# Order of the preparation of batch 0's state recurrence, and of batch 1's gate and centring

**Trace summary.** One profiled execution on the slowest core, in us unless ns is written; L12 is line 12 of the kernel. 1 busy time (PEld: TensorE's weight loads), 2 busy tenths in 40 slices (PEclk: granted clock), 3 DMA queues, 4 the chain that ended last, 5 costly groups with the idle time before them and its releaser, 6 DMA issues.

```text
span 102.6 us, 1887 instructions; the slowest of 8 cores (98.2 to 102.6 us)
## 1 busy us (share of the span) xinstructions
PE 87.7 (85%) x659; PEld 69.2 (67%) x659; DVE 72.6 (71%) x230; ACT 37.9 (37%) x107; POOL 42.0 (41%) x69
## 2 busy tenths in 40 slices
PE   6970529999999899999999989899768969999961
PEld 2540229997888789987787948688546747788730
DVE  5130301468788789887867779969999999659981
ACT  5000201034363443535334393456037778224200
POOL 5000004000009500000000337999999999858930
PEclk9999755579999999999999999999999999999999
DMA  2988999400000000000000000000000000000001
GB/s 65 138 34 204 250 357 279 176 2 0 6 3 0 0 0 3 0 6 0 0 0 0 0 0 6 0 0 3 0 0 0 3 6 0 0 0 6 0 0 51
DMA packets 2305, 4.11 MB, mean 40 GB/s; under 512 B 276, under 2 KB 1444, under 8 KB 2296
## 3 DMA queue, kind: packets, MB, share of 16 engines
q1 hardware_dynamic: 1728, 3.41, 11.3%
q10 hardware_dynamic: 568, 0.58, 5.9%
HBM read 3.86 MB, written 0.13 MB: 39 GB/s over the span
## 4 chain that ended last, share of the span: by engine, by line
PE 55%; DVE 24%; DMA 12%; issue 4%; SPq 1%; ACT 1%; DVEq 0%
PE bank L279 53%; DVE V L913 13%; DMA W<-w 12%; DVE ES L699 2%; SPq L261 1%; PE bank L411 1%; DVE E L248 1%; DVE XN L628 1%; DVE WXG L625 1%; DVE HI L254 1%; DVE inv L831 1%; DVE TRI L625 1%; DVE adec L625 1%; ACT HI L978 1%; DVE p L844 0%
## 5 line engine op out<-in xcount | busy, mean ns | idle before, releaser
L913 DVE TENSOR_TENSOR_SCAN V<-bank,HI 128x128 f32<-128x128 f32 x64 | 22.1, 398 | 2.6 <-PE bank L279 2.5
L254 POOL TENSOR_TENSOR HI<-V,CR 128x256 f32<-128x256 f32 x30 | 21.9, 762 | 2.0 <-DVE V L913 2.0
L279 PE MATMUL bank<-TRI,E 128*128 128x128 f32 x128 | 17.6, 280 | 1.2 <-DVE E L248 1.2
L279 PEld LDWEIGHTS bank<-TRI,E 128*128 128x128 f32 x128 | 15.9, 191 | 3.5 <-issue 1.8
L978 ACT ACTIVATE HI<-bank 128x512 f32<-128x512 f32 x16 | 9.5, 595 | 14.4 <-PE bank L279 14.4
L279 PE MATMUL bank<-Y,BITS 128*128 128x512 bf16 x32 | 9.9, 380 | 0.3 <-ACT HI L978 0.3
L1145 POOL TENSOR_SCALAR root_of<-mv 128x1 f32<-128x1 f32 x2 | 0.5, 254 | 22.5 <-DVE mv L789 22.4
L279 PE MATMUL bank<-XC,W 128*128 128x128 f32 x44 | 9.5, 301 | 0.0
L699 DVE TENSOR_REDUCE ES<-bank 128x64 f32<-128x256 f32 x16 | 6.8, 424 | 2.8 <-PE bank L279 2.5
L279 PE MATMUL bank<-RI,L 68*128 68x256 f32 x32 | 8.7, 394 | 0.0
L279 PE MATMUL bank<-idle 128*128 128x512 bf16 x21 | 7.3, 489 | 1.0 <-DVE idle L630 1.0
(11 more groups left out here) (157 smaller groups left out, 174.5 us busy)
## 6 DMA issues: line engine op xcount, KB each, us to landing
ROWS<-rows SPq DMA_DIRECT2D x1, 912.0 KB, 10.8
W<-w SPq DMA_DIRECT2D x2, 256.0 KB, 7.0
W<-w SPq DMA_DIRECT2D x1, 512.0 KB, 11.3
W<-w SPq DMA_DIRECT2D x1, 384.0 KB, 12.6
W<-w SPq DMA_DIRECT2D x1, 320.0 KB, 10.4
W<-w SPq DMA_DIRECT2D x1, 192.0 KB, 12.5
W<-w SPq DMA_DIRECT2D x1, 160.0 KB, 9.1
RI<-ind ACTq DMA_DIRECT2D x1, 136.0 KB
```

What stands on the lines that cost most here:

```text
L254: return e.tensor_tensor(HI[:, u, own].rearrange("p (g t) -> p g t", g=groups), V[:, u % NV, own].rearrange("p (g t) -> p g t", g=groups), ...
L279: return nc.tensor.matmul(o, a, b, start=start, stop=stop, **k)
L913: x = nc.vector.tensor_tensor_scan(V[:, u % NV, gs], bank[u % NBANKS][:, gs], HI[:, u, gs], 0.0, ALU.max, ALU.min)
```

**Starting point.**

| what | us |
|---|---|
| median of 3 runs | 104.38 (104.15 to 104.52) |
| the profiled execution, its own time | 104.41 |
| span of its slowest core, core 2 | 102.6 (all cores 98.2 to 102.6) |
| PE busy in the span | 87.7 (85%) |
| DVE busy | 72.6 (71%) |
| POOL busy | 42.0 (41%) |
| ACT busy | 37.9 (37%) |
| PE busy, of the 5.00 us from 60 to 65 | 4.18 |
| DVE busy, of the same | 4.48 |
| DVE busy, of the 15.00 us from 70 to 85 | 15.00 |
| PE busy, of the same | 12.07 |

**Task.**

```python
# x = x + graph attention block (4 rounds), then x = x + this block, S = 128, d_inner = 256, d_state = 16:
xr, gate = jnp.split(x @ W_in.T, 2, axis=-1)
xc = jax.nn.silu(causal_conv(xr + t_emb, W_conv) + b_conv)
xn = (xc - mu) / jnp.sqrt(var + 1e-05) * ln_g + ln_b
Bm, Cm, dt = jnp.split(xn @ W_xproj.T, 3, axis=-1)
dt = jnp.tanh(dt @ W_dt.T + b_dt) * 0.01
Ad = 1.0 + dt * -jnp.tanh(A_log)
Bd = Bm * jnp.minimum(jnp.linalg.norm(xn, axis=-1, keepdims=True), 1.0)
def step(h, inputs):
    ad, bd, xt, ct = inputs
    h = jnp.clip(h * ad[:, :, None] + bd[:, :, None] * xt[:, None, :], -10.0, 10.0)
    return (h, jnp.einsum('bd,bdh->bh', ct, h))
y = ys + D * xn
return y * jax.nn.silu(gate) @ W_out.T
```

**Modification.** On VectorE `input_weights`, `running_sums` and unit 0's outer product stand ahead of the last three operations for Y3, and `centre(1)` stands behind the first two scans. On TensorE `gate(1)` stands behind unit 0's products, `project(1)` behind the lower bound of unit 0, and 2 warm-up products stand in place of 5. On ScalarE `gates(1)` stands behind unit 0's copy.

```diff
-WARM = (8, 4, 2, 2, 5)
+WARM = (8, 4, 2, 2, 2)
...
             stay_warm(WARM[4], 1)
             turn_convolved(1)
-            gate(1)
...
                 if u == 0:
+                    gate(1)
+                    lower(0)
                     project(1)
-                    lower(0)
...
             products(0)
             first_part(0)
+            input_weights(0)
+            running_sums(0)
+            next_outer()
             left_over(0)
             second_part(0)
             all_parts(0)
-            input_weights(0)
-            running_sums(0)
-            next_outer()
             growth(0)
             output_weights(0)
             spread(1)
             moments(1)
             next_outer()
-            centre(1)
             scan(0, 0)
             scan(0, 1)
+            centre(1)
             causal(0)
...
             turned(1)
-            gates(1)
...
-            side = {0: lambda: keep_rows(0), 1: lambda: keep_weights(0), 2: lambda: step_size(1), 3: lambda: squares(1), 6: lambda: keep_rows(1), 7: lambda: keep_weights(1)}
+            side = {0: lambda: (gates(1), keep_rows(0)), 1: lambda: keep_weights(0), 2: lambda: step_size(1), 3: lambda: squares(1), 6: lambda: keep_rows(1), 7: lambda: keep_weights(1)}
```

**After the run.** The kernel now needs 0.85% more time.

The changed kernel took 105.35 us (105.0 to 105.58, 5 runs), the kernel before 104.38 us (104.15 to 104.97, 5 runs): a ratio of 1.0085, 95% interval 1.0046 to 1.0125. It is slower, by about 0.9 us. A ratio and its interval leave out the slow runs, in which the cores of one die show a lower granted clock; the medians include them. The profiled execution took 105.58 us; the span of its slowest core, core 6, is 103.8 us.

A forecast was written before the change was run, and what follows sets the result against it. The prediction took TensorE as the limit where the change acts. It summed 0 to 0.2 us from the bound product, plus 0.45, less up to 0.2, to about 0.3 us more: 104.6 us, range 103.9 to 105.2.

The forecast's parts named there:

- Y3 meets GpSimd's outer product, and unit 0's bound product comes 0 to 0.2 us later: Batch 0's Y3 on VectorE, beside GpSimd's outer product: expected at 63.6 to 63.9 us, adding 0 to 0.2 us.
- The gate out of the way lets the products start 0.6 us sooner: TensorE's queue: without batch 1's gate, 0.61 us of products, unit 0's products could start right behind the transposes.
- The projection behind the lower bound costs about 0.45 us: TensorE's queue: batch 1's projection, which filled the eviction wait before, adds about 0.45 of its 0.54 us.
- GpSimd being earlier gives up to 0.2 us back: GpSimd: its earlier work was to take up to 0.2 us off the time.
- The three warm-up products stood in a wait: TensorE: the three warm-up products taken away stood in a wait for the transposes; no separate term in the sum.
- The centring, behind two scans, takes only time in which VectorE waits: VectorE: the centring, moved behind two scans, frees it only where it was going to wait; no separate term.
- The strongest way to a faster kernel: VectorE keeps Y3's parts undelayed, Y3 at 63.1 us, 0.6 less 0.45 us saved, about 104.1 us; faster given 0.32.

**Why the prediction was 0.75 us short.**

The forecast was 104.6 us, slower by 0.2%, in a range to 105.2; measured were 105.35 us. The main cause of the 0.9 us is VectorE's new order beside GpSimd's work: with that order alone in the kernel before, the way from the inverse decay's scan to the last output grew by 1.00 of the 1.09 us that the whole change added, and with GpSimd's first outer product made to wait for Y3 the changed kernel took 104.23 us, against 104.58 us for the kernel before beside it.

The forecast also named less than its own terms give: 0 to 0.2 us from the bound product, plus 0.45, less up to 0.2 are 0.25 to 0.65 us, or 104.63 to 105.03 us, where it said 0.3 us and 104.6.

- *Y3 meets GpSimd's outer product, and unit 0's bound product comes 0 to 0.2 us later.* The meeting was foreseen, its size was not, and this is the step that failed. I put the outer product of unit 0 ahead of Y3 at its free duration of 0.74 us, and let the three parts of Y3 share GpSimd's 1.72 us, which gave Y3 at 63.6 to 63.9 us. But 1.72 us was GpSimd's operation in the state in which it is held; free, it takes 1.07 us. After the change GpSimd's operation ran first and VectorE's pair was held, 1.74 us; then the conversion was held again by GpSimd's next work, 0.71 instead of 0.22 us. Y3 came at 64.53 us and the bound product 0.82 us later than before. So TensorE was no longer the limit there: the chain of waits ran through VectorE from 61.10 to 64.55 us, and TensorE waited 0.58 and 0.62 us for it.
- *The gate out of the way lets the products start 0.6 us sooner.* They started at 2.48 us after the scan (2.44 before), as they waited 0.58 us for the held outer product. With GpSimd's outer product made to wait for Y3 they started at 1.75 us, right behind the transposes.
- *The projection behind the lower bound costs about 0.45 us.* At unit 1's first scan it cost 0.39 us in the changed kernel (1.21 us later than before, with the bound product 0.82 later) and 0.36 us when VectorE's order was put back, but in that run only 0.11 us were left at the end: VectorE's later operations met GpSimd at other moments and lost less (XN 0.71 instead of 0.98 us). A delay at that scan doesn't reach the end whole, contrary to what I assumed.
- *GpSimd being earlier gives up to 0.2 us back.* Its first outer product ended 1.50 us earlier, but two operations on it waited 1.47 us for batch 1's moments (mean and variance), which VectorE made 0.96 us later; its first weighting starts 12.86 us after the scan, before 12.59.
- *The three warm-up products stood in a wait.* Not wholly: without them the transposes start 1.47 us after the scan instead of 1.72, and the chain of waits of the kernel before ran through the five. In the changed kernel this bought nothing, as unit 0's products waited for the outer product. The granted clock from 60 to 65 us is 1.00, as before.
- *The centring, behind two scans, takes only time in which VectorE waits.* It fits: it was held too, 1.35 us against 0.95 before, and VectorE still waited 0.34 us for TensorE behind it and the scans (0.62 before).
- *The strongest way to a faster kernel: the parts undelayed, 0.6 less 0.45 us.* Its mechanism is what one wait more made, GpSimd's first outer product behind Y3, and it is worth more: the bound product 0.69 us earlier than before, unit 1's scan 0.30, the end of the core 0.78 us earlier. Of the 0.48 us gained behind that scan 0.23 are XN (0.75 instead of 0.98 us); the last 0.25 were not taken apart.

The busy times of the two kernels by stretch (PE, PEld, DVE, ACT, POOL, each with its instructions, then the granted clock, DMA share and GB/s) show part of it from afar, the changed kernel here:

```profile
60.00:65.00 5.00, 3.07 (x18) 1.90 (x18) 4.43 (x12) 2.14 (x5) 3.23 (x6) 1.00 0.01 3
```

TensorE was busy 4.18 us of this stretch before and is busy 3.07 us after, while VectorE stands at 4.43 (4.48 before). Of TensorE's 1.11 us less, 0.64 are the three warm-up products taken away; the rest is work that now falls behind 65 us. A held operation counts as busy, so that the share of VectorE doesn't show that its outer products and the conversion lost 1.49 us.

**What to carry to other kernels.**

Before an operation is moved on VectorE, look at what GpSimd starts on the same signal: an operation that makes GpSimd's input ready releases GpSimd on top of whatever stands next. Take the free duration of both from rows where the other engine is idle, and count on a loss in a chain of small dependent operations: where GpSimd's work fell beside the three parts of Y3 here, one of them was held each time, for 0.49 or 0.81 us. If the chain is urgent and GpSimd's work isn't, one wait on GpSimd for the end of the chain can be worth more than any order: here 1.87 us from scan to end against the changed kernel, and 0.78 us against the kernel before.

**What the runs showed of the hardware.**

VectorE and GpSimd hold each other up by whole operations. VectorE's pair of fp32 outer products with both inputs in SBUF took 0.74 us or 1.74 us, GpSimd's 1.07 us or 1.72 us, and never both the short time when they overlapped. Two kinds of operation that read a PSUM bank were not held: the reciprocal of a bank took 0.24 us in the middle of GpSimd's outer product before the change, as it did with GpSimd idle after it, and the scans beside GpSimd's row of outer products took 0.41 us, where all 64 of a core average 0.40. The Trainium skill, "SBUF — State Buffer", section "SBUF: two separate sides", states this as an exclusive lock on a port pair, held for the whole instruction by whichever starts first of a GpSimd operation and a VectorE operation in a two-port mode or with two SBUF inputs (the latter only against a GpSimd operation that reads SBUF). The durations agree with a lock for the whole instruction; the recorded starts don't follow "whichever starts first".

Before the change GpSimd's outer product is recorded at 62.15 us and VectorE's at 62.20, and GpSimd's was held; after it they stand at 61.35 and 61.38, and VectorE's was held. GpSimd is recorded first both times, by 0.05 and 0.03 us, so which of the two wins can't be read from these starts. On all 8 cores of either kernel VectorE's pair took the same time to within 0.01 us (0.74 or 0.75 before, 1.74 after), and each of VectorE's two orders gave the same in the other kernel, so it is no chance of one execution; what decides it stays open.
